# Attention scores from head pairs stacked in a 96-row contraction, with q and k parts rearranged through scratch memory

**Profile.** The page is one execution under the profiler, slowest core; times in us unless marked ns, Lnnn a source line. Parts: engine busy times, 40 slices in busy tenths (PEclk is TensorE's granted clock), DMA queues, the critical chain, the costliest instruction groups (busy, mean ns, idle before and its releaser), DMA issues.

```text
span 3467.7 us, 79516 instructions
## 1 busy us (share of the span) xinstructions
PE 3155.3 (91%) x25344; PEld 2726.1 (79%) x25344; DVE 2576.5 (74%) x5948; ACT 1796.8 (52%) x6982; POOL 1447.6 (42%) x1939
## 2 busy tenths in 40 slices
PE   0008999999999999999999999999999999999998
PEld 0006888888888888888888888888888888888887
DVE  8976777777777777777777777777777777777764
ACT  1004555555555555555555555555555555555553
POOL 3012444444444444444444444444444444444433
PEclk9999999999999999999999999999999999999999
DMA  8631011101110111011101110111011101110110
GB/s 295 239 134 25 20 23 26 23 20 23 25 24 20 23 26 23 20 23 26 23 20 23 26 24 20 23 25 24 20 23 24 25 20 23 23 26 20 23 20 10
DMA packets 115652, 130.11 MB, mean 38 GB/s; under 512 B 13404, under 2 KB 103660, under 8 KB 115204
## 3 DMA queue, kind: packets, MB, share of 16 engines
q1 hardware_dynamic: 99488, 101.84, 12.8%
q0 software_dynamic: 6144, 16.79, 1.7%
q10 hardware_dynamic: 9572, 5.91, 0.6%
HBM read 74.15 MB, written 16.78 MB: 26 GB/s over the span
## 4 chain that ended last, share of the span: by engine, by line
PE 90%; DVE 5%; issue 3%; DMA 1%; POOL 0%; ACT 0%; SPq 0%; DVEq 0%; POOLq 0%
PE b_g L848 11%; PE b_g L850 9%; PE b_g L849 8%; PE b_ct L896 8%; PE b_pt L881 6%; PE b_s L850 5%; PE b_s L849 5%; PE b_s L848 5%; PE b_y L848 4%; PE b_y L849 4%; PE b_y L850 4%; PE b_s L867 4%; DVE lows L561 3%; PE b_m L1017 2%; PE b_m L848 2%
## 5 line engine op out<-in xcount | busy, mean ns | idle before, releaser
L449 ACT ACTIVATE early<-b_s,nm 128x128 f32<-128x128 f32 x2048 | 723.4, 366 | 405.1 <-DVE nm L643 394.5
L368 POOL TENSOR_TENSOR hh_lo<-late,hh_hi 128x256 fp32r<-128x256 f32 x640 | 471.6, 737 | 740.1 <-ACT hh_hi L462 734.3
L848 PE MATMUL b_g<-z2T_hi,gu_w_hi 128*128 128x256 f32 x2560 | 773.1, 302 | 0.0
L850 PE MATMUL b_g<-z2T_hi,gu_w_lo 128*128 128x256 f32 x2560 | 715.9, 280 | 0.0
L849 PE MATMUL b_g<-z2T_lo,gu_w_hi 128*128 128x256 f32 x2560 | 714.6, 279 | 0.0
L364 POOL TENSOR_TENSOR late<-late 128x256 f32<-128x256 f32 x512 | 391.7, 765 | 697.3 <-ACT late L529 369.0
L687 DVE SCALAR_TENSOR_TENSOR late<-late,b_g 128x256 f32<-128x256 f32 x640 | 268.4, 419 | 422.4 <-ACT late L537 410.1
L848 PEld LDWEIGHTS b_g<-z2T_hi,gu_w_hi 128*128 128x128 f32 x2560 | 483.0, 189 | 87.8 <-issue 62.6
L849 PEld LDWEIGHTS b_g<-z2T_lo,gu_w_hi 128*128 128x128 f32 x2560 | 484.0, 189 | 0.0
L850 PEld LDWEIGHTS b_g<-z2T_hi,gu_w_lo 128*128 128x128 f32 x2560 | 483.3, 189 | 0.0
L643 DVE TENSOR_REDUCE nm<-b_s 128x4 f32<-128x512 f32 x512 | 351.2, 686 | 91.9 <-PE b_s L850 91.7
(11 more groups left out here) (147 smaller groups left out, 7154.8 us busy)
## 6 DMA issues: line engine op xcount, KB each, us to landing
early<-in_table SPq DMA_DIRECT2D x58, 866.5 KB, 4.3
kbd<-early SPq DMA_DIRECT2D x512, 64.0 KB, 2.5
out<-late SPq DMA_DIRECT2D x64, 256.0 KB, 2.1
late<-in_table,gi POOLq DMA_INDIRECT x128, 2.9
late<-in_down ACTq DMA_DIRECT2D x1, 1024.0 KB
late<-in_gate ACTq DMA_DIRECT2D x2, 512.0 KB
late<-in_up ACTq DMA_DIRECT2D x2, 512.0 KB
late<-in_wq ACTq DMA_DIRECT2D x1, 256.0 KB
```

The source lines that it names most:

```text
L368: pool.tensor_tensor(hh[1][:, u % HBUF, :], hw[:, u % 2, :], hh[0][:, u % HBUF, :].bitcast(F32), ALU.subtract).then_inc(h_lo, 1)
L449: act.activation(pr[:, q % PRS, j, :], b_s[q % 2][:, SEQ * j:SEQ * j + SEQ], ACT.Exp, bias=nm[:, q, j:j + 1], accum_out=sm[:, s, hd:hd + 1 ...
L848: pe.matmul(dst, lhs[0], rhs[0], start=start, stop=False, **kw)
L850: return pe.matmul(dst, lhs[1], rhs[0], start=False, stop=stop, **kw)
```

**Old kernel.**

| what | value |
|---|---|
| device time, median of 3 runs | 3470.75 us (3469.84 to 3473.57) |
| profiled execution: span (no separate device time of it is recorded) | 3467.7 us |
| TensorE matmul, busy | 3155.3 us, 91% |
| VectorE, busy | 2576.5 us, 74% |
| ScalarE, busy | 1796.8 us, 52% |
| GpSimd, busy | 1447.6 us, 42% |
| chain that ended last | TensorE 90%, VectorE 5%, issue 3%, DMA 1% |
| mean granted TensorE clock | 0.995 |
| DMA traffic, first slice of 40 / slices 4 to 39 | 295 GB/s / 20 to 26 GB/s |

**Task.**

```python
def attn(x, Wq, bq, Wk, bk, Wv, bv, Wo, bo):          # x = layernorm(h)
    q = (x @ Wq.T + bq).reshape(B, S, 16, 16)
    k = (x @ Wk.T + bk).reshape(B, S, 16, 16)
    v = (x @ Wv.T + bv).reshape(B, S, 16, 16)
    scores = jnp.einsum('bqhd,bkhd->bhqk', q, k) * SCALE
    scores = jnp.where(mask, scores, -10000.0)
    attn = softmax(scores, axis=-1) + 1e-09
    ctx = jnp.einsum('bhqk,bkhd->bqhd', attn, v).reshape(B, S, D)
    return ctx @ Wo.T + bo
h = tok(x, ...)
h = h + attn(layernorm(h), ...)
h = h + ffn(layernorm(h), ...)      # 8 experts (6 weighted per token) + shared part
```

**Patch.** The scores of two heads become one matmul of 96 contraction rows: three terms of 32 rows, where q is stacked as high, low, high and k as high, high, low. Four heads in a bank then take two matmuls of 256 columns in place of three of 512. The parts can't be stacked across partitions by the engines that evict them, so they go through scratch in memory: k's two parts are written out (2 DMAs), q's parts are written three times in stacked order (3 DMAs), the stacked k is read back with its zeros kept (6 DMAs), and the stacked q is read back (1 DMA), where eight DMAs filled `kbd` before. The evictions of q move from slot 10 to slot 9, on ScalarE ahead of the copy of `wT`, and on VectorE ahead of `keep_pT`.

```diff
-        kbd = sb("kbd", [P, 2, GS, KT, HT, SEQ], F32R)
+        qst = sb("qst", [TERMS * PAIR, PAIRS, KT, GT], F32R)
+        kst = sb("kst", [TERMS * PAIR, 2, PAIRS, KT, GS, SEQ], F32R)
+        q_rows = nc.dram_tensor("q_rows", [TERMS * PAIR, PAIRS, KT * GT], F32).ap()
+        k_parts = nc.dram_tensor("k_parts", [2, P, KT * GT], F32).ap()
...
-                    sp.wait_ge(k_ready, at(e, KT, KT))
+                    def put_k(part, ready):
+                        sp.wait_ge(ready, at(e, KT, KT))
+                        if later(e):
+                            sp.wait_ge(k_in, at(e - 1, K_IN, K_IN))
+                        sp.dma_start(k_parts[part], kT[:, part].rearrange("p t s n -> p (t s n)")).then_inc(k_out[part], 16)
+
+                    def put_q(part, ready):
+                        sp.wait_ge(ready, at(e, KT, KT))
+                        if later(e):
+                            sp.wait_ge(q_in, at(e - 1, Q_IN, Q_IN))
+                        for term in range(TERMS):
+                            if Q_TERM[term] == part:
+                                r = PAIR * term
+                                sp.dma_start(q_rows[r:r + PAIR].rearrange("x i y -> i x y"),
+                                             qT[part][:].bitcast(F32).rearrange("p t n -> p (t n)")).then_inc(q_out[part], 16)
+
+                    put_k(0, k_hi)
+                    put_k(1, k_ready)
+                    put_q(0, q_hi)
+                    put_q(1, q_ready)
                     if later(e):
                         sp.wait_ge(s_done, at(e - 1, STEPS, STEPS))
-                    for j in range(HT):
-                        sp.dma_start(kbd[DK * j:DK * j + DK, :, :, :, j, :].bitcast(F32).rearrange("p c s t n -> p (c s t) n"),
-                                     kT[DK * j:DK * j + DK].rearrange("p c s t n -> p (c s t) n")).then_inc(kbd_ready, 16)
+                    for part in range(2):
+                        sp.wait_ge(k_out[part], at(e, 16, 16))
+                        for term in range(TERMS):
+                            if K_TERM[term] == part:
+                                for hh in range(2):
+                                    r = PAIR * term + DK * hh
+                                    sp.dma_start(kst[r:r + DK, hh].bitcast(F32).rearrange("d i t s n -> d i (t s n)"),
+                                                 k_parts[part].rearrange("(i h d) x -> h d i x", i=PAIRS, h=2)[hh]).then_inc(k_in, 16)
+                    for part in range(2):
+                        sp.wait_ge(q_out[part], at(e, Q_OUT[part], Q_OUT[part]))
+                    sp.dma_start(qst[:].bitcast(F32).rearrange("x i t n -> x (i t n)"),
+                                 q_rows.rearrange("x i y -> x (i y)")).then_inc(q_in, 16)
...
# ScalarE, slot 9, after k's high part and ahead of wT (was in slot 10, after cu)
+                            act.wait_ge(q_done, at(e, 1, 1))
+                            if later(e):
+                                act.wait_ge(q_out[0], at(e - 1, Q_OUT[0], Q_OUT[0]))
+                            for kt in range(KT):
+                                act.activation(qT[0][:, kt, :], b_s[0][:, GT * kt:GT * kt + GT], ACT.Identity,
+                                               bias=bq_s[:, kt:kt + 1]).then_inc(q_hi, 1)
...
# VectorE, slot 9, after k's low part and ahead of keep_pT (was in slot 10)
+                        for kt in range(KT):
+                            dve.wait_ge(q_hi, at(e, KT, KT))
+                            dve.scalar_tensor_tensor(qT[1][:, kt, :], b_s[0][:, GT * kt:GT * kt + GT],
+                                                     bq_s[:, kt:kt + 1], qT[0][:, kt, :].bitcast(F32),
+                                                     ALU.add, ALU.subtract).then_inc(q_ready, 1)
...
-                    pe.wait_ge(q_ready, at(a, KT, KT))
-                    pe.wait_ge(kbd_ready, at(a, KBD, KBD))
+                    pe.wait_ge(q_in, at(a, Q_IN, Q_IN))
+                    pe.wait_ge(k_in, at(a, K_IN, K_IN))
...
-                t, heads = c // 2, slice(c % 2 * 4, c % 2 * 4 + 4)
-                m = passes(b_s[q % 2][:], [x[:, t, SEQ * s:SEQ * s + SEQ] for x in qT],
-                           [kbd[:, part, s, t, heads, :].rearrange("p j n -> p (j n)") for part in range(2)], start=False)
+                t = c // 2
+                for j in range(2):
+                    i = c % 2 * 2 + j
+                    m = pe.matmul(b_s[q % 2][:, 2 * SEQ * j:2 * SEQ * j + 2 * SEQ], qst[:, i, t, SEQ * s:SEQ * s + SEQ],
+                                  kst[:, :, i, t, s, :], start=False, stop=(j == 1))
```

More of the change, by code:

```diff
@@ L58 @@
 UNROLL = 4
+PAIR = 2 * DK
+PAIRS = HT // 2
+TERMS = 3
+Q_TERM = (0, 1, 0)
+K_TERM = (0, 0, 1)
 def at(g, per_group, k):
@@ L155, in build @@
         zT, qT = pair("zT", [P, KT, GT]), pair("qT", [P, KT, GT])
-        kT = early_view(2, GS, KT, SEQ)
-        kbd = sb("kbd", [P, 2, GS, KT, HT, SEQ], F32R)
+        kT = early_view(2, KT, GS, SEQ)
+        qst = sb("qst", [TERMS * PAIR, PAIRS, KT, GT], F32R)
+        kst = sb("kst", [TERMS * PAIR, 2, PAIRS, KT, GS, SEQ], F32R)
+        q_rows = nc.dram_tensor("q_rows", [TERMS * PAIR, PAIRS, KT * GT], F32).ap()
+        k_parts = nc.dram_tensor("k_parts", [2, P, KT * GT], F32).ap()
         v_s = late_view(GS, D)
@@ L207, in build @@
             "stats2", "mean2", "var2", "rstd2", "z_ready", "hb_ready"))
-        z_posed, zT_hi, zT_ready, k_done, k_hi, k_ready, kbd_ready = (sem(n) for n in (
-            "z_posed", "zT_hi", "zT_ready", "k_done", "k_hi", "k_ready", "kbd_ready"))
+        z_posed, zT_hi, zT_ready, k_done, k_hi, k_ready = (sem(n) for n in (
+            "z_posed", "zT_hi", "zT_ready", "k_done", "k_hi", "k_ready"))
+        k_out = [sem("k_out_hi"), sem("k_out_lo")]
+        q_out = [sem("q_out_hi"), sem("q_out_lo")]
+        k_in, q_in = sem("k_in"), sem("q_in")
         q_done, q_hi, q_ready = (sem(n) for n in ("q_done", "q_hi", "q_ready"))
@@ L227, in build @@
         ROUTE = 12
-        KBD = 16 * HT
+        K_IN, Q_IN = 16 * 2 * TERMS, 16
+        Q_OUT = [16 * Q_TERM.count(part) for part in range(2)]
         W_LOADS = 16 * 28
@@ L305, in _ @@
             pool.memset(p10[:, :, E + 1:E + 2], -2.0).then_inc(consts, 1)
-            pool.memset(kbd[:].bitcast(F32), 0.0).then_inc(consts, 1)
+            pool.memset(kst[:].bitcast(F32), 0.0).then_inc(consts, 1)
             pool.wait_ge(w_load, W_LOADS)
@@ L502, in step @@
                             if later(e):
-                                act.wait_ge(kbd_ready, at(e - 1, KBD, KBD))
+                                act.wait_ge(k_out[0], at(e - 1, 16, 16))
                             for kt in range(KT):
-                                act.activation(kT[:, 0, :, kt, :].bitcast(F32R),
+                                act.activation(kT[:, 0, kt].bitcast(F32R),
                                                b_s[1][:, GT * kt:GT * kt + GT].rearrange("p (s n) -> p s n", s=GS),
                                                ACT.Identity, bias=bk_s[:, kt:kt + 1]).then_inc(k_hi, 1)
+                            act.wait_ge(q_done, at(e, 1, 1))
[4 more added lines that the diff above has]
+                                               bias=bq_s[:, kt:kt + 1]).then_inc(q_hi, 1)
                     if f is not None and t == 9:
@@ L516, in step @@
                         act.activation(cu.rearrange("p s n -> p (s n)"), b_ct[:], ACT.Copy).then_inc(cu_ready, 1)
[L517 to L522, removed]
                     if f is not None and 9 <= t < 9 + E // 2:
@@ L737, in step @@
                     if e is not None and t == 9:
+                        if later(e):
+                            dve.wait_ge(k_out[1], at(e - 1, 16, 16))
                         for kt in range(KT):
                             dve.wait_ge(k_hi, at(e, KT, KT))
-                            dve.scalar_tensor_tensor(kT[:, 1, :, kt, :].bitcast(F32R),
+                            dve.scalar_tensor_tensor(kT[:, 1, kt].bitcast(F32R),
                                                      b_s[1][:, GT * kt:GT * kt + GT].rearrange("p (s n) -> p s n", s=GS),
-                                                     bk_s[:, kt:kt + 1], kT[:, 0, :, kt, :],
+                                                     bk_s[:, kt:kt + 1], kT[:, 0, kt],
                                                      ALU.add, ALU.subtract).then_inc(k_ready, 1)
+                        if later(e):
+                            dve.wait_ge(q_out[1], at(e - 1, 16, 16))
+                        for kt in range(KT):
[3 more added lines that the diff above has]
+                                                     ALU.add, ALU.subtract).then_inc(q_ready, 1)
                     if a is not None and 2 <= t < 2 + STEPS:
@@ L783, in step @@
                             stat2(e)
[L784 to L789, removed]
                     if f is not None and t == 8:
```

**Outcome.** The kernel now needs 10.6% more time.

The changed kernel takes 3837.95 us (median; 3834.37 to 3841.04), against 3470.3 us before: 1.1059 of the time before, 95% interval 1.1044 to 1.1075. It is 368 us slower, and outside the range that was given.

What follows compares the result with a forecast made beforehand. The prediction took TensorE to bound the kernel where the change acts. Its terms, 3471 - 235 + 50 + 30 + 20, came to about 3335 us; it predicted 3330 us, range 3255 to 3440, with chance 0.88 of faster by over 0.2%.

Steps and rivals of the forecast that it cites:

- TensorE bounds the kernel: Where the change acts, TensorE is busy 91% of the span and makes up 90% of the chain of waits.
- 0.46 us come off each of 512 scores blocks: Scores matmuls: three passes of about 0.69 us become two half-width ones of about 0.23 us, saving about 235 us.
- VectorE has less slack in the shortened slots: Shortened slots, plus the longer transfer exposed in the first steps: about 20 us given back.
- The copy of wT now follows q's eviction: ScalarE evicts q's high part (0.83 us) before wT; TensorE stalls about 0.8 us in some 62 steps, about 50 us.
- The read of q goes out about 4.8 us after q's low part is evicted: Late in the step, q's read lands near 1532 to 1533; half a microsecond per step, about 30 us, the uncertain term.
- The 2.9 MB of a group were set against 295 GB/s: Transfers per group: some 2.9 MB against the best slice's 295 GB/s might move q's landing from 1532 to 1533.
- The strongest way to a slower kernel: Trips through memory take some 4 us more; TensorE waits about 4.5 us at each step's first scores, near 3580 us.

**Why the prediction was wrong.**

The main cause of the 368 us: q's way through memory takes too long, because the writes of q to scratch run on about 4 of the 16 DMA engines. The last of them takes over 10.5 us from issue until it is there, the read of q has to wait for it, and so TensorE stands ready 6.6 us before the stacked operands are there, in each of some 62 steps. It was shown by changing the writes alone: with q written in partition order, an outermost dimension of 128 on both sides where it was 4 on one, they landed in 2.5 to 3.3 us, and the kernel took 3602.25 us instead of 3837.95. Cutting each write into four of 32 rows, with the same addresses, also brought their landing to 1.7 us, although the kernel gained only 45 us, since the added issues and the reads of k took back most of it.

A second shape stood behind the first: the reads of k land in 16 partitions each. With q written in partition order and k landing in 64 partitions (the scores then read zeros in place of k) the kernel took 3394 us; with only the order of k's source rows changed, 3584 us. With no transfers after the first group it takes 3371.15 us. So the balance is: the halved scores with what they bring -99 us, the bytes that stay when both shapes are wide +23 us, the narrow landing of k +208 us (18 of them the source order), the narrow write of q +236 us. These are differences between kernels in this order, so their sum, +368 us, is the measured one by construction. No run widened k's landing alone. In the changed kernel it could hardly have shown, because q's read leaves when q's writes are there, and these took as long with the reads of k moved behind them.

The Trainium skill names the first mechanism, in "DMA: Bandwidth & Descriptors", section "Why a DMA increments its semaphore by 16 and not by 1": the number of engines is the largest one up to 16 that divides the slowest dimension of both access patterns. With 4 on one side and 128 on the other that gives 4, and the trace agrees: 0.28 of 16 engines busy, and about 4.2 rows in flight at any time. For the second, the Trainium skill's page "SBUF — State Buffer", section "Door 1: The DMA port swizzle (why `[64,N]` ≈ `[32,N]`)" says that a transfer's rate depends on how many of 16 ports its partitions reach; by its formula 16 adjacent partitions reach 4 and 64 reach 8. The 158 against 246 GB/s of the stretches with the two landings agree in direction; no run here counts ports.

Point by point:

- *TensorE bounds the kernel, and 0.46 us come off each of 512 scores blocks, about 235 us.* The block was right: 0.46 us from the mask to the transposes in place of 0.92. As a gain of time it was too much: without the transfers the whole kernel gains 99 us. Cut each step at the starts of its eight mask matmuls, which open the scores blocks: over the seven slots 0 to 6 between them 3.2 us should go, and the run without transfers loses only about 1.9 (26.77 to 24.90 us), because slot 6 did not shrink (5.15 to 5.40 us) and slot 0 shrank by 0.08 only.
- *VectorE has less slack in the shortened slots, and that and the first steps cost about 20 us.* Named rightly, sized too low, and not VectorE alone. Without the transfers slot 6 misses its 0.46 us and adds 0.25, slot 0 misses 0.38 and slot 5 0.19: about 1.3 us in each of 62 steps, near 80 us. In slot 6 some 0.35 us go at the transposes, which wait for an eviction of VectorE, and most of the rest at an operand that GpSimd delivers; in slot 0 TensorE waits for an eviction of ScalarE. In the chain of that run VectorE is 20% and ScalarE 13%, where TensorE alone was 90%.
- *The copy of wT now follows q's eviction, and TensorE stalls 0.8 us a step for it, about 50 us.* It waits 0.6 us in each of 63 steps, 37.7 us in all. About right, somewhat smaller.
- *The read of q goes out about 4.8 us after q's low part is evicted, by the issue times of the transfers alone, and lands 4.5 to 5.5 us later; TensorE waits half a microsecond a step, about 30 us.* This is the step that failed, and by its start: q's writes, which q's read has to wait for, had no time of their own in it. The last one took over 10.5 us, so the read went out about 11 us after q's low part, and TensorE waited 6.6 us a step, 430 us in all. The read itself was priced about right: 5.4 us. The 2.9 MB of a group were set against 295 GB/s, the best slice of the table's load, for transfers of a quite different shape: q's writes moved 105 GB/s with no read beside them, and the stretch of k's reads, once q was written wide, 158 GB/s with all engines busy. The diff, with `"x i y -> i x y"` of 4 by 32 rows and the slices of 16 partitions, showed the difference in shape. A nearer row lay in the trace before: from 1521.5 to 1527, with the eight DMAs that fill 16 partitions of `kbd` each, 80 GB/s at a DMA share of 0.60.
- Without its 30 us for that wait the prediction's sum is 3306 us, and the kernel without transfers after the first group took 3371 us. So the matmul half was some 65 us too hopeful, but its time is inside the stated range; the transfers took the time out of it.
- *The strongest way to a slower kernel is that writes and reads queue behind each other, TensorE waits about 4.5 us a step, and the time is near 3580 us.* The place of the loss was right and its size still too small. The queueing is not the cause of the slow writes: with the reads of k moved behind the read of q, the writes still took over 10 us. Queueing showed in q's reads once the writes were wide: they then landed in 7.4 us behind reads of k into 16 partitions, and in 4.1 us behind those into 64.
- Not in the prediction: the half clock behind each wait. The granted clock falls to 0.50 while TensorE waits and stays there for the first microseconds of the step, so slot 0 takes 4.48 us. With the wait filled by matmuls, slot 0 took 2.78 us and a steady step 1.3 us less (over 62 steps an estimated 80 of the 368 us), although that kernel as a whole was no faster (3839.64 us), since the extra matmuls came late at the loop's beginnings.

**What to carry to other kernels.**

A transfer's time is read from its shape and not from its bytes alone: look at the outermost dimension of both sides and at the number of partitions that it lands in, and price it from a row of the same shape, or call the price unknown. Where one transfer must wait for another, as a read for the write before it, the first needs a time of its own in the sum: the issue times alone are not enough. In this kernel a DMA share near a quarter (0.28), while the chain waited for one transfer, was the sign that it ran on few engines; a share near one at 158 GB/s was the sign that its rows were slow. Work taken off the bounding engine pays only as far as the next engine is behind it: here 235 us of matmul spacing were worth 99 us with the transfers out of the way. That the parts have to go through memory at all was the plan of the change; no run tried another way.

**What the runs showed of the hardware that was not expected.**

Transfers of 128 rows of 2 KB with an outermost dimension of 4 kept about 4.2 packets in flight, 84 ns a row, and the last of three was there over 10.5 us after its issue; the same rows with an outermost dimension of 128 landed in 2.5 to 3.3 us. With all 16 engines busy, the stretch of reads into 16 partitions moved 158 GB/s; with 64 partitions it was 246 GB/s at a share of 0.86. The writes ahead of them moved 348 and 365 GB/s. The order of the source rows in memory made only 18 us of difference over the whole kernel, by one run. After a wait of 6.6 us TensorE's granted clock was 0.50 at the start of the step, and the matmuls of 256 columns there started every 0.21 us instead of every 0.12.
